# Attention sums as three half-precision products of high and low parts, in a graph network of four layers

### What does this kernel compute?

```python
def _L0_gnn_ref(h, adj, W):
    Wh = h @ W.T
    norms = jnp.linalg.norm(Wh, axis=1, keepdims=True)
    sim = Wh @ Wh.T / (norms * norms.T + EPS)
    mask = (adj > 0) | jnp.eye(N, dtype=bool)
    alpha = jax.nn.softmax(jnp.where(mask, sim, -jnp.inf), axis=1)
    return alpha @ Wh

def _gat_heads(x, adj_mask, W, a):          # one head of 256 in the second call
    Wh = jnp.einsum('nf,hfo->hno', x, W)
    src = jnp.einsum('hno,ho->hn', Wh, a[:, :O])
    dst = jnp.einsum('hno,ho->hn', Wh, a[:, O:])
    e = jax.nn.leaky_relu(src[:, :, None] + dst[:, None, :], ALPHA)
    attn = jax.nn.softmax(jnp.where(adj_mask[None, :, :], e, NEG), axis=-1)
    return jnp.einsum('hnm,hmo->hno', attn, Wh)
```

### Which lines change?

In both stages the fp32 attention weights and the fp32 values are each split into an fp16 high part and an fp16 remainder, and each product becomes three fp16 products into the same bank: high x high, high x low, low x high. ScalarE writes the high parts and VectorE the remainders; the exponentials or weights pass through a small fp32 ring (5 and 3 places). In the cosine stage there are three cosine banks and three sum banks, and the turned adjacency rows have a pair of banks of their own; the sums of rows 0 to 7 stand between the cosine tiles, behind the tiles named in `sums_behind`, with their `finish` likewise; three conversions and three turns move up among the transposes of the unit vectors. In the one-head stage the order of the products is changed: for each tile t, all row tiles of a chunk are summed at once in four banks (three in the last chunk). The tests of ranges get upper and lower bounds for fp16.

```diff
-            dve.tensor_reduce(least[:, :], nsq[:, 0:NT - 1], axis=AX.X, op=ALU.min).then_inc(least_ok, 1)
+            c.step(dve.tensor_scalar(fits[:, 0, :], nsq[:, :], 1.0, None, ALU.is_ge))
+            c.step(dve.scalar_tensor_tensor(out=fits[:, 1, :], in0=nsq[:, :], scalar=LONGEST, in1=fits[:, 0, :],
+                                            op0=ALU.is_le, op1=ALU.mult))
+            dve.tensor_reduce(least[:, :], fits[:, 1, 0:NT - 1], axis=AX.X, op=ALU.min).then_inc(least_ok, 1)
...
     pe.wait_ge(adj.rows_ok, r + 1)
-    if r >= 2:
-        pe.wait_ge(adj.kept, r - 1)
+    if r >= len(banks):
+        pe.wait_ge(adj.kept, r + 1 - len(banks))
     for c in range(NT):
-        wide, narrow = banks[r % 2]
+        wide, narrow = banks[r % len(banks)]
...
-        pt = [space[:, NT * a:NT * (a + w)].rearrange("p (t i) -> p t i", i=w) for a, w in CH]
+        pt = [space[:, NT * a:NT * (a + w)].bitcast(F16).rearrange("p (q t i) -> p q t i", q=2, i=w) for a, w in CH]
+        ring = early[:, 0:PT_RING * 512].rearrange("p (n i) -> p n i", i=512)
...
         uT = [s.sb(f"uT{p}", [128, 2, NP], F32R) for p in range(2)]
+        hT16 = g.hT[:, :, :].rearrange("p f i -> p (f i)").bitcast(F16)
+        whi = hT16[:, 0:NT * (D + 1)].rearrange("p (t o) -> p t o", o=D + 1)
+        first = s.sb("first", [128, D], F16)
+        wlo = [first[:, :] if t == 0 else hT16[:, NT * (D + 1) + (t - 1) * D:NT * (D + 1) + t * D]
+               for t in range(NT)]
...
-        cosb = [s.ps(f"cosb{i}", [128, 512], F32) for i in range(4)]
-        ag = [s.ps(f"ag{i}", [128, 512], F32) for i in range(4)]
+        cosb = [s.ps(f"cosb{i}", [128, 512], F32) for i in range(3)]
+        ag = [s.ps(f"ag{i}", [128, 512], F32) for i in range(3)]
+        wide, narrow = (s.ps(k, [128, 512], F32) for k in ("wide", "narrow"))
         measured = s.sem("measured")
         norm_ok, inv_ok, unit_ok, turned, hi_ok, lo_ok, cos_mm, exp_ok, mask_ok, pt_ok, agg_mm, rsum_ok, agg_out, diag_ok = (
             s.sem(k) for k in ("norm_ok", "inv_ok", "unit_ok", "turned", "hi_ok", "lo_ok", "cos_mm", "exp_ok",
                                "mask_ok", "pt_ok", "agg_mm", "rsum_ok", "agg_out", "diag_ok"))
         few_ok, few_mm, few_out = (s.sem(k) for k in ("few_ok", "few_mm", "few_out"))
-
-        banks = [(ag[2 * i][:, :].bitcast(F16), ag[2 * i + 1][:, :].bitcast(F16)) for i in range(2)]
-        turns = {(0, 7): 0, (0, 8): 1, (0, 9): 2, (0, 10): 3, (1, 3): 4, (1, 4): 5, (1, 5): 6, (1, 6): 7,
-                 (1, 7): 8, (1, 8): 9, (1, 9): 10}
-        converts = {(0, 0): 2, (0, 2): 3, (0, 4): 4, (0, 6): 5, (0, 8): 6, (0, 10): 7, (1, 0): 8, (1, 2): 9, (1, 4): 10}
-        keeps = {(0, 3): 4, (0, 5): 5, (0, 7): 6, (0, 9): 7, (0, 10): 8, (1, 0): 9, (1, 1): 10}
+        whi_ok, wlo_ok, ones_ok, part_ok, phi_ok = (s.sem(k) for k in ("whi_ok", "wlo_ok", "ones_ok", "part_ok", "phi_ok"))
+
+        banks = [(wide[:, :].bitcast(F16), narrow[:, :].bitcast(F16))]
+        turns = {1: 3, 3: 4, 5: 5, 7: 6, 9: 7, 13: 8, 15: 9, 17: 10}
+        converts = {1: 5, 3: 6, 5: 7, 9: 8, 11: 9, 13: 10}
+        keeps = {2: 4, 4: 5, 6: 6, 8: 7, 12: 8, 14: 9, 16: 10}
+        high_parts = {n: (2 * (n - 2), 2 * (n - 2) + 1) for n in range(2, 8)}
+        low_parts = {n: (2 * (n - 4), 2 * (n - 4) + 1) for n in range(4, 10)}
+        sums_behind = {16: 0, 18: 1, 20: 2, 23: 3, 26: 4, 28: 5, 30: 6, 32: 7}
+        finishes = {17: 0, 19: 1, 21: 2, 24: 3, 27: 4, 29: 5, 31: 6}
...
             for t in range(NT):
                 pe.wait_ge(unit_ok, t + 1)
-                if t >= 4:
-                    pe.wait_ge(lo_ok, t - 3)
+                if t >= 3:
+                    pe.wait_ge(lo_ok, t - 2)
                 for f in range(2):
-                    mm = pe.transpose(cosb[t % 4][:, f * 128:(f + 1) * 128], unit[:, t % 3, f * 128:(f + 1) * 128],
+                    mm = pe.transpose(cosb[t % 3][:, f * 128:(f + 1) * 128], unit[:, t % 3, f * 128:(f + 1) * 128],
                                       g.ident[:, :])
                 mm.then_inc(turned, 1)
+                if t in (5, 8):
+                    turn_rows(pe, g, adj, banks, (t - 5) // 3)
             pe.wait_ge(lo_ok, NT)
+            turn_rows(pe, g, adj, banks, 2)
 
             def cosines(c):
                 a, w = CH[c]
                 for t in range(NT):
                     n = NT * c + t
-                    if n >= 4:
-                        pe.wait_ge(exp_ok, n - 3)
+                    if n >= 3:
+                        pe.wait_ge(exp_ok, n - 2)
                     for q, (p, r) in enumerate(((0, 0), (0, 1), (1, 0))):
                         for k in range(2):
-                            mm = pe.matmul(cosb[n % 4][:, 0:w], uT[p][:, k, t * 128:(t + 1) * 128],
+                            mm = pe.matmul(cosb[n % 3][:, 0:w], uT[p][:, k, t * 128:(t + 1) * 128],
                                            uT[r][:, k, a:a + w], start=q == 0 and k == 0, stop=q == 2 and k == 1)
                     mm.then_inc(cos_mm, 1)
-                    if (c, t) in turns:
-                        turn_rows(pe, g, adj, banks, turns[c, t])
-
-            def add_up(c):
-                for r in range(CH[c][0] // 128, (CH[c][0] + CH[c][1]) // 128):
-                    if r >= 4:
-                        pe.wait_ge(agg_out, r - 3)
-                    off = r * 128 - CH[c][0]
-                    for t in range(NT):
+                    if n in turns:
+                        turn_rows(pe, g, adj, banks, turns[n])
+                    if n in sums_behind:
+                        add_up(sums_behind[n])
+
+            def add_up(r):
+                c = r // 4
+                if r == 0:
+                    pe.wait_ge(ones_ok, 1)
+                    pe.wait_ge(wlo_ok, NT)
+                if r >= 3:
+                    pe.wait_ge(agg_out, r - 2)
+                off = r * 128 - CH[c][0]
+                for t in range(NT):
+                    if r % 4 == 0:
                         pe.wait_ge(pt_ok, NT * c + t + 1)
-                        mm = pe.matmul(ag[r % 4][:, 0:D + 1], pt[c][:, t, off:off + 128], wh[:, t, :],
-                                       start=t == 0, stop=t == NT - 1)
-                    mm.then_inc(agg_mm, 1)
-
-            cosines(0)
-            cosines(1)
-            pe.wait_ge(adj.kept, NT)
-            add_up(0)
-            cosines(2)
-            add_up(1)
+                    hi, lo = (pt[c][:, m, t, off:off + 128] for m in range(2))
+                    pe.matmul(ag[r % 3][:, 0:D + 1], hi, whi[:, t, :], start=t == 0, stop=False)
+                    pe.matmul(ag[r % 3][:, 0:D], hi, wlo[t], start=False, stop=False)
+                    mm = pe.matmul(ag[r % 3][:, 0:D + 1], lo, whi[:, t, :], start=False, stop=t == NT - 1)
+                mm.then_inc(agg_mm, 1)
+
+            for c in range(3):
+                cosines(c)
+            for r in range(8, NT):
+                add_up(r)
             pe.wait_ge(few_ok, 1)
             pe.wait_ge(exp_ok, 3 * NT)
             pe.transpose(cosb[0][0:1, 0:128], adj.fewest[:, :], g.ident[:, :]).then_inc(few_mm, 1)
-            add_up(2)
 
         @block.scalar
         def _(act):
@@ -507,17 +537,35 @@
             for t in range(NT):
                 act.wait_ge(turned, t + 1)
                 act.activation(uT[0][:, :, t * 128:(t + 1) * 128],
-                               cosb[t % 4][:, 0:D].rearrange("p (f i) -> p f i", i=128), ACT.Copy).then_inc(hi_ok, 1)
+                               cosb[t % 3][:, 0:D].rearrange("p (f i) -> p f i", i=128), ACT.Copy).then_inc(hi_ok, 1)
+                if t in (2, 5, 8):
+                    convert_rows(act, g, adj, 2 + t // 3)
+
+            def high(n):
+                c, t = n // NT, n % NT
+                act.wait_ge(part_ok, n + 1)
+                act.activation(pt[c][:, 0, t, :], ring[:, n % PT_RING, 0:CH[c][1]], ACT.Copy).then_inc(phi_ok, 1)
+
             for c in range(3):
                 w = CH[c][1]
                 for t in range(NT):
                     n = NT * c + t
                     act.wait_ge(cos_mm, n + 1)
                     if t == 0:
-                        act.wait_ge(adj.rows_ok, (ROWS_EARLY, 8, NT)[c])
-                    act.activation(pt[c][:, t, :], cosb[n % 4][:, 0:w], ACT.Exp).then_inc(exp_ok, 1)
-                    if (c, t) in converts:
-                        convert_rows(act, g, adj, converts[c, t])
+                        act.wait_ge(adj.rows_ok, (2, 8, NT)[c])
+                    if n >= PT_RING:
+                        act.wait_ge(pt_ok, n - PT_RING + 1)
+                    act.activation(ring[:, n % PT_RING, 0:w], cosb[n % 3][:, 0:w], ACT.Exp).then_inc(exp_ok, 1)
+                    if n >= 3:
+                        high(n - 3)
+                    if n in converts:
+                        convert_rows(act, g, adj, converts[n])
+                    for i in high_parts.get(n, ()):
+                        if i < NT:
```

(183 more changed lines are left out.)

6 lines of the change are left out of this document (removed).

### What does the profiler show before the change?

One profiled execution on the slowest core, in us unless ns is written; L12 is line 12 of the kernel. 1 busy time (PEld: TensorE's weight loads), 2 busy tenths in 40 slices (PEclk: granted clock), 3 DMA queues, 4 the chain that ended last, 5 costly groups with the idle time before them and its releaser, 6 DMA issues. The chain is left out here.

```text
span 1208.7 us, 19260 instructions
## 1 busy us (share of the span) xinstructions
PE 1035.1 (86%) x7446; PEld 803.1 (66%) x7446; DVE 713.2 (59%) x1125; ACT 450.3 (37%) x760; POOL 258.3 (21%) x190
## 2 busy tenths in 40 slices
PE   4899974999995879888999999999999967568883
PEld 3688731899994458646747668576785745368883
DVE  4373267889894545185225645355463536599964
ACT  4631045576753420242223323233332324444532
POOL 1000003587980000050000000000000020167870
PEclk9799986999997789978799999999999988779997
DMA  7000010000000000101200000000000000000001
GB/s 291 8 1 1 1 37 0 2 1 0 0 2 28 1 0 1 41 23 32 64 1 1 1 0 0 0 0 0 0 0 1 1 16 5 0 2 1 0 2 47
DMA packets 13771, 18.39 MB, mean 15 GB/s; under 512 B 3485, under 2 KB 11576, under 8 KB 13698
## 3 DMA queue, kind: packets, MB, share of 16 engines
q1 hardware_dynamic: 13426, 17.20, 4.2%
q10 hardware_dynamic: 272, 0.26, 0.1%
HBM read 16.07 MB, written 1.39 MB: 14 GB/s over the span
## 5 line engine op out<-in xcount | busy, mean ns | idle before, releaser
L1216 DVE SCALAR_TENSOR_TENSOR gat8h_neg<-gat8h_row,gat_hj,g_AT 128x586 f16<-128x586 f32 (+1 forms) x176 | 146.9, 914 | 20.1 <-PE gat8h_ag L1072 15.6
L1063 PE MATMUL gat8h_ag<-gat8h_vv,gat8h_neg 128*128 128x260 f16 x792 | 146.1, 276 | 10.3 <-ACT gat8h_vv L1164 10.3
L1065 PE MATMUL gat8h_ag<-gat8h_vv,g_AT 128*128 128x130 f16 x792 | 141.3, 221 | 0.0
L2041 PE MATMUL steps_sums<-g_AT,ggnns_nm 128*128 128x512 f16 (+1 forms) x660 | 129.0, 354 | 7.7 <-DVE ggnns_nm L2266 4.8
L2068 PE MATMUL steps_gate<-steps_uv,ggnns_gw 128*128 128x512 f32 (+1 forms) x540 | 125.8, 372 | 0.0
L1434 DVE SCALAR_TENSOR_TENSOR gat3h_neg<-gat3h_row,gat_hj,g_AT 128x1354 f16<-128x1354 f32 x72 | 111.2, 1619 | 8.1 <-ACT gat3h_copied L1395 7.7
L1307 PE MATMUL gat3h_ag<-gat3h_vv,gat3h_neg 128*128 128x132 f16 x968 | 95.1, 225 | 17.9 <-POOL gat3h_neg L1352 9.7
L2041 PEld LDWEIGHTS steps_sums<-g_AT,ggnns_nm 128*128 128x128 f16 x660 | 63.4, 98 | 70.6 <-DVE ggnns_nm L2266 5.9
L2068 PEld LDWEIGHTS steps_gate<-steps_uv,ggnns_gw 128*128 128x128 f32 x540 | 95.6, 189 | 16.4
L1307 PEld LDWEIGHTS gat3h_ag<-gat3h_vv,gat3h_neg 128*128 128x128 f16 x968 | 90.7, 100 | 22.2 <-POOL gat3h_neg L1352 10.7
L1726 POOL TENSOR_TENSOR g_x<-g_x,g_m2b 128x256 f32<-128x256 f32 x11 | 7.5, 713 | 422.0 <-issue 422.0
(11 more groups left out here) (366 smaller groups left out, 1899.8 us busy)
## 6 DMA issues: line engine op xcount, KB each, us to landing
cos_space<-in_adj_dram SPq DMA_DIRECT2D x6, 677.0 KB, 16.2
cos_early<-in_adj_dram SPq DMA_DIRECT2D x4, 677.0 KB, 11.7
out_dram<-g_x SPq DMA_DIRECT2D x5, 256.0 KB
g_x<-in_x_dram SPq DMA_DIRECT2D x2, 512.0 KB, 5.5
l_mw<-in_L_lin_dram SPq DMA_DIRECT2D x2, 512.0 KB, 4.1
gates_wst<-in_r_WT_dram SPq DMA_DIRECT2D x1, 768.0 KB
gates_wst<-in_z_WT_dram SPq DMA_DIRECT2D x1, 768.0 KB
gates_wst<-in_h_WT_dram SPq DMA_DIRECT2D x1, 768.0 KB
```

What stands on the lines that cost most here:

```text
L1063: pe.matmul(out[:, 0:4 * V1], neg[c][:, t, off:off + 128], vv[e][:, t, 0:4, :], start=t == 0, stop=False)
L1065: pe.matmul(out[:, 2 * V1:4 * V1], g.AT[:, t, i * 128:(i + 1) * 128], vv[e][:, t, 4:6, :], start=False, stop=False)
L1216: dve.scalar_tensor_tensor(out=neg[c][:, t, 0:valid[c]], in0=line(c), scalar=hj[:, t, bass.ds(h, 1)], in1=g.AT[:, t, starts[c]:starts[c] + ...
L2041: mm = pe.matmul(sums[number[("sum", c, m)] % 2][:, 0:w], nm[p][:, t, f * 128:(f + 1) * 128], adj[:, t, a:a + w], start=t + p == 0, stop=t ...
```

### How long did it take before?

| | |
|---|---|
| runs | 1211.49, 1206.09, 1207.69 us; median 1207.69 us |
| profiled execution | time 1210.49 us, span 1208.7 us, mean granted clock 0.918 |
| busy share of the span | TensorE matmul 86%, weight load 66%, VectorE 59%, ScalarE 37%, GpSimd 21% |
| cosine stage | 40.5 us (first cosine matmul) to 148.6 us (last sum) |
| one-head prelude's test done, one-head sums | 444.1 us; 449.9 to 505.0 us |

### What was expected?

TensorE was taken to set the time around the change, with the cosine stage's first 16 tiles turning VectorE-bound. 1207.7 - 6 (one-head stage) - 1.5 (cosine stage) = 1200.2 us; predicted 1200 us, range 1191 to 1209.

### Faster or slower?

Faster: a run takes 0.89% less time than it did.

The changed kernel takes 1198.11 us (1197.29 to 1199.04, four runs) against 1208.74 us before (1206.09 to 1211.49): ratio 0.9911, 95% interval 0.9895 to 0.9927, so 10.6 us faster. The profiled execution took 1197.29 us, its span is 1195.5 us, 13.2 us shorter than that of before; 2.6 us of that difference belong to the two executions picked and not to the kernels.

The account below looks back on a forecast made before the run.

Parts of the forecast that it names:

- Three half-precision products in place of one fp32 product: Both stages: three products cost 0.34 us against 0.44 us for one, 12 us less TensorE work in each stage.
- One-head stage: 46 us in place of 55: One-head stage: two VectorE passes a tile, 43 us plus 3 us of filling against 55 us, 8.5 us saved, net 6.
- 2.3 us back for the range check: Ahead of the one-head stage: the range check, after the last values, adds 2.3 us.
- 3 us of filling: One-head stage: 3 us added to the 43 us of VectorE's passes over the tiles.
- the first 16 tiles "VectorE-bound": Cosine stage: masks 12, remainders 10, low parts 5, kept rows 10, together 37 us against 26 us of TensorE work.
- end near 147 us: Cosine stage: behind tile 16 TensorE has 61 us left; 86 + 61 gives this end, against 148.6 us.
- the danger on the other side: First 16 cosine tiles: idle TensorE's granted clock falls and ScalarE-VectorE handshakes stretch, costing 10 us more, 1211 us; slower 0.12.
- Net 1.5 us from the cosine stage: Cosine stage: ends near 147 us against 148.6 us, taking 1.5 us off the kernel's time.

### Why the time came out near the prediction, and one reason for it was wrong

The measured gain of 10.6 us comes from the one-head stage, whose sums ended 9.0 us earlier: each fp32 product had become three cheaper half-precision products, in an order that lets TensorE run without waiting for the split weights. With the one-head half of the change alone the kernel took 1198.4 us, with both halves 1198.1 us, and with the cosine half alone 1210.6 us, against 1207.7 to 1208.7 us before. The forecast was 1200 us, with 6 us from the one-head stage and 1.5 us from the cosine stage. That it came within 2 us is in part luck: it had 3 us too little for the first and 1.5 us too much for the second.

- **Three half-precision products in place of one fp32 product, 0.34 against 0.44 us.** Right. The starts in the trace after are 0.34 us apart, and 363 products of the one-head stage took 42.4 us from first to last start where 121 fp32 products took 54.7 us. The Trainium skill, TensorE: Matmul & The Clock Gate, section "Back-to-back issue gap", gives the spacing of an isolated matmul at full clock as its columns over 2.4 GHz plus 2.5 ns, an estimate of 110 ns for 257 columns, and says that a sustained stream departs from it, upwards at few columns and downwards at many. The stream in this trace runs at 0.11 us a product, as the isolated figure has it.

- **One-head stage: 46 us in place of 55, 8.5 us saved, 2.3 us back for the range check, net 6.** The mechanism was right and the first term too small. The forecast counted 3 us of filling for the new stage and none for the old (and 46 against 55 us is 9 us, of which it took 8.5). From the spreading of the row to the last sum it was 57.3 us before (447.7 to 505.0) and 46.4 us after (449.6 to 496.0): 10.9 us saved. What stands ahead of it, the check above all, cost 1.9 us (449.6 against 447.7). Net 9.0 us measured.

- **Why it could be saved.** VectorE needs about 1.3 us a tile for its two passes, and the new order puts four row tiles of products, 12 products of 0.11 us or 1.33 us, behind each tile. With half precision but the old order, the cosine half included, the kernel took 1208.7 us: TensorE did three products and waited, one weight tile every 1.27 us for the first ten, and the sums ended at 503.8 us. With the new order but fp32 products it took 1208.2 us, the products 54.9 us as before. The gain needs both: the cheaper product, and an order in which a dearer weight tile is used for four row tiles as soon as it appears. The forecast assumed this balance from the diff without naming the order as its condition.

- **Cosine stage: the first 16 tiles "VectorE-bound", 37 us of its work against 26 us of TensorE's; first sum at 86, end near 147 us.** The times were right (86.7 and 146.3 us) and the reason was wrong. This is the step that failed. Between 44 and 86 us VectorE was busy 29.4 of 42 us, so it had less than 37 us of work and did not set the pace. Nor does 86 us follow from the forecast's terms, which give 44.5 + 37 = 81.5 us; that the first sum came at 86.7 us was luck. What bound was a ring of waits: TensorE's turn waits for the one pair of turn banks, which VectorE frees; VectorE stands before a remainder that waits for ScalarE's high part; ScalarE makes that behind the exponential of a later cosine tile and whatever else stands in its queue; and the cosine tiles after a turn wait behind the turn. TensorE lost 9.7 us in four such waits. With nothing changed but the place of the kept row, ahead of the remainder and not behind it, the wait fell to 5.0 us, the first sum came 7.9 us earlier (3.1 us of it by a higher clock) and the kernel took 1191.4 us, 6.7 us less. A load that sets the pace can't be moved away by changing an order; a ring can. Taking away seven eighths of the remainders' columns moved the first sum by 7.0 us too, in the fastest of four executions, but only 2.4 us of that was less waiting and 4.4 us was clock: VectorE then waited longer for ScalarE (15.4 against 12.2 us). So VectorE's work is part of the ring, and that run alone would not tell the two accounts apart.

- **The clock.** Named only as the danger on the other side, for 10 us; it was there and cost about 4 us. After a wait of 2.37 us the granted clock was 0.66 in 54 to 59 us, in part the lower of its two levels (1.2 and 2.4 GHz). It was 0.66 again in 69 to 74 us, behind a wait of 2.20 us, and 24 cosine matmuls took 7.06 us there, against 5.72 us in the run with narrow remainders, whose clock was 1.00 throughout. The Trainium skill, TensorE: Matmul & The Clock Gate, section "A second HAM failure mode: psum-queue depth-cycling", says that TensorE idling often between groups of matmuls makes its clock swing between the two levels, and that throughput suffers from it; the trace agrees in the changed kernel, while waits of 1.7 to 1.9 us in the run with narrow remainders left the clock at 1.00. The length of one wait doesn't decide it: behind a wait of 2.18 us the changed kernel kept 1.00 (59 to 69 us), behind one of 2.08 us the kernel with the kept row moved had 0.69.

- **Net 1.5 us from the cosine stage.** Near in the stage (2.3 us), wrong in what reaches the end: nothing. Between the last aggregate of the stage and VectorE's first instruction of the next pass 4.7 us pass, against 2.2 us before; the profile puts VectorE's idle time there (4.42 against 1.90 us) down to TensorE's queue. In the middle of that gap the changed kernel's DMA queues move three packets of instructions, the kernel before's none until its last 0.1 us. The changed kernel, 146.4 to 153.0 us:

```profile
DMA packets 3, 0.03 MB, mean 5 GB/s; under 512 B 0, under 2 KB 0, under 8 KB 0
## 3 DMA queue, kind: packets, MB, share of 16 engines
q8 instruction: 1, 0.02, 1.0%
q14 instruction: 2, 0.02, 0.9%
```

  All kernels with the new cosine program show 4.4 to 4.7 us there, the three with the old one 2.2 to 2.3 us. So the longer gap comes with that program, and code being loaded is what the trace shows in it. That the loading causes it wasn't tried.

- **Not in the forecast: about 4 us in untouched stages.** In the trace after, 1.8 us were gained between the one-head sums and the gated steps, and 3.1 us between the gated steps and layer 3's sums, where the granted clock was 0.66 and 0.72 for 10 us each before, 0.83 and 0.84 after. The code of both stretches is the same in every kernel, yet the first lasted 101.9 to 106.5 us in the eight traces (longest with the cosine half alone) and the second 110.2 to 113.6 us (longest in the kernel before; 111.3 us with the fp32 order alone). So they differ from trace to trace by as much as is to be explained, and what sets them is open. 2.6 us of the traces' difference is due to the executions picked; with 9 us in the one-head stage that leaves 1 to 2 us of the 10.6 us to such stretches.

### What carries over to other kernels?

When products get cheaper by splitting operands, the price moves to the engines that split. Put as many products behind each split tile as take the splitting engines the next one (here 12 of 0.11 us behind 1.3 us), and the cheaper product shows; in the order that put only three products behind each fresh tile, it didn't. When three engines hand tiles around in one stage, read the waits and not the busy shares: if no engine is full, look for a resource of one copy whose release stands in a queue behind something that waits for the far end of the ring, and move the release ahead of it. And read a stage's gain at the start of the next stage, not at its own end.

### What did the runs show of the hardware?

The gap between two blocks was 4.4 to 4.7 us in the five kernels with the changed cosine program ahead of it, with three packets of instructions moved in the middle of it, and 2.2 to 2.3 us in the three with the old one; what makes it longer wasn't tried. Where the granted clock had been 0.66 over 5 us, 12 cosine matmuls begun in that stretch took 3.90 us, against 3.00 us at 1.00. A VectorE pass with 64 of 512 columns took 0.23 us, against 0.69 us.
